# A graph network in two layers: one-hots of the second layer over each tile's own 16 nodes, and three tiles of a chunk picked as columns in both layers

## The chip, the cores and the metric

The kernel runs on one core of a Trainium2 chip. The metric is the device time of one execution in microseconds (us), the median of several.

## The reference

200,000 edges with a source, a destination (sorted), 64 attributes and one of 16 types join 12,500 nodes of 64 values. Layer 1 sends each edge's source row through the matrix of its type and sums the results by destination. Layer 2 is a message network with two small dense layers and a mean by destination.

```
def layer0(x, w, src, dst, etypes):
    h = x[src]
    msg = sum((h * (etypes == r)[:, None]) @ w[r] for r in range(16))
    return segment_sum(msg, dst, 12500)

def layer1(x, e, W1m, b1m, W2m, b2m, W1u, b1u, W2u, b2u, src, dst):
    h = silu(concat([e, x[src], x[dst]], -1) @ W1m + b1m)
    mean = segment_mean(h @ W2m + b2m, dst)
    return silu(concat([x, mean], -1) @ W1u + b1u) @ W2u + b2u

x = layernorm(x + layer0(x, ...)); x = layernorm(x + layer1(x, ...))
```

## The kernel before, in words

**Tiles.** The edges are cut into 1,563 tiles of 128 edges, 8 tiles (`T`) to a group, 196 groups (`NG`), and 4 groups (`U`) to a chunk, 49 chunks (`NC`). An edge stands on a partition. Since edges are sorted by destination, the destinations of a tile lie within 16 nodes (`WT`), those of a group within 128 (`W`); at the start the kernel checks this on the data and takes the branch `fits > 0` that is described here, else a general one.

**Getting the source rows.** In both layers GpSimd gathers the source rows of a tile from DRAM by an indirect DMA (line 540; from `x_rows` in layer 1 and from `p_tab` in layer 2), with a list `idx` that VectorE copies (line 838) when the tile buffer of four groups before has been read. Of the 32 tiles of a chunk, the last two (`BY_1`, `BY_2`) are not gathered. Their rows are picked as columns: `columns` holds the node values transposed in SBUF (x on partitions 0 to 63, p on 64 to 127), and for each of the 256 edges ScalarE (lines 632 and 678; 44 of 64 in each group in layer 1, 36 of 64 in layer 2) or VectorE (lines 937 and 1063; 20 and 28) copies one column of 64 floats at an address from a register to `picked`. VectorE does it as an addition of `zero`, in SBUF, on bytes. The registers are loaded 16 at a time (line 374) from rows of `lists`, which SyncE loads for each chunk (line 426). TensorE transposes the picked columns back by a product with the identity.

**Layer 1** for a group: VectorE makes one-hots of 16 nodes times 8 types for each edge (line 386), splits the rows in two by the type's half (line 859), TensorE multiplies them into sums by type and node (line 1218), and VectorE adds these to a ring (line 966). Eight groups later a chunk's sums go through the 16 matrices (line 1153); `middle` normalizes the new node values and stores, for each node, p (its part of the message as a source) to `p_tab`, q (its part as a destination, with the bias) to `q_tab`, and more. `split` writes q as a sum of three bfloat16 numbers (lines 908 to 915).

**Layer 2** for a group: VectorE makes one-hots of each edge over the group's 128 nodes (line 386), TensorE transposes them (line 1279) into PSUM, ScalarE copies them to SBUF (line 670). TensorE then sums into one bank `pre` the products of the edge attributes (line 1266) and, for each tile, the three parts of q: transposed one-hots times 128 rows of `q_tab`, which SyncE loads with one DMA a group (line 494). VectorE adds the gathered p (line 1084), ScalarE takes silu (line 684), TensorE sums by destination with the one-hots (line 1138), and VectorE adds the sums to a ring (line 1075). Ten groups later the node part runs for a chunk.

**Order.** There is no scheduler: each engine runs its own program, `pipeline`, a loop unrolled over 16 groups, whose step k does the stages for groups k, k-1, k-2 and so on. They meet at semaphores. GpSimd's program is nothing but: wait for the list of the group, then issue its gathers.

Of the kernel before, what the change touches and what calls it, by code (L numbers as in the profile page):

```python
# [8 lines left out]
I32 = mybir.dt.int32  # L9
# [17 lines left out]
BY_1, BY_2 = 2, 2  # L27
BY_ENGINE = max(BY_1, BY_2)
ACT_1, DVE_1 = 44, 20
ACT_2, DVE_2 = 36, 28  # L30
# [48 lines left out]
def gnn_kernel(nc, x_rows, x_t, src_tab, dst_tab, type_tab, src_rows, edge_t, w_rel, w_msg1, b_msg1,  # L79
# [19 lines left out]
    q_tab = nc.dram_tensor("q_tab", (NP, 3 * D), BF16).ap()  # L99

    with ExitStack() as ctx:
# [11 lines left out]
        lists = sb("lists", [P, max(NT, U * BY_ENGINE * P, NG * (H + 2) + 256)], I32)  # L113
# [17 lines left out]
        picked = sb("picked", [P, 2, BY_ENGINE * P])  # L131
        xs = sb("xs", [D1, 2 * P])
        p_st = sb("p_st", [P, 2, D])
        q_f = sb("q_f", [P, 2, D])
        q_st = sb("q_st", [P, 2, 3, D], BF16)
# [11 lines left out]
        ident_bf = sb("ident_bf", [P, P], BF16)  # L147
# [15 lines left out]
        oh_t = agg_1[:, 4128:4128 + GE].bitcast(BF16).rearrange("p (u e) -> p u e", u=2)  # L163
        q_gat = agg_1[:, 5152:5152 + 768].bitcast(BF16).rearrange("p (t k f) -> p t k f", t=T, k=3)
# [10 lines left out]
        roff_i = lists[32:33, 0:NG * H]  # L175
        base_i = lists[32:33, NG * H:NG * (H + 1)]
        eoff_i = lists[32:33, NG * (H + 1):NG * (H + 2)]
        rows_i = lists[D:D1, 0:U * BY_ENGINE * P].rearrange("p (u e) -> p u e", u=U)
# [15 lines left out]
        tb_c, d_1, t_off = spare(NT), spare(NT), spare(NT)  # L194
# [5 lines left out]
        hot_bf = onehot_1.bitcast(BF16)  # L200
# [5 lines left out]
        row_at = [picked[0:ROWS, k, :].bitcast(I32) for k in range(2)]  # L206
        qwin = apart_1[:, 0:384].bitcast(BF16).rearrange("p (u f) -> p u f", u=U)
        pre_u = apart_1[:, 384:384 + 2 * D].rearrange("p (b f) -> p b f", b=2)
        fin = apart_1[:, 512:512 + 2 * D].rearrange("p (b f) -> p b f", b=2)
# [10 lines left out]
        oh_ps = [bank[6][:, :].bitcast(BF16), bank[7][:, :].bitcast(BF16)]  # L220
# [10 lines left out]
        s_eye_bf = sem("s_eye_bf")  # L231
# [38 lines left out]
        m_split = sem("m_split")  # L270
        m_clear = sem("m_clear")
# [61 lines left out]
        N_SUM = 4  # L333
# [36 lines left out]
        def node_values(eng, t, before, count, of, first_at):  # L370
            start = BY_ENGINE * P - U * of + t.slot * of + before
            for first in range(start, start + count, LOADED):
                n = min(LOADED, start + count - first)
                _, at_ = nc.values_load_multi_w_load_instructions(  # L374
                    rows_i[0:1, t.place // U, first:first + n], engines=[eng.engine], min_val=first_at,
# [9 lines left out]
        def window_onehot(eng, out_ap, d_ap):  # L385
            return eng.tensor_tensor(  # L386
                out_ap.rearrange("p (t w) -> p t w", t=T),
                iota[:, 0:W].rearrange("p (a w) -> p a w", a=1).to_broadcast([P, T, W]),
                d_ap.rearrange("p (t a) -> p t a", a=1).to_broadcast([P, T, W]), ALU.is_equal)

        def hot_half(t, j):
            first = (t.slot * GE + j * W) * 2
            return hot_bf[:, first:first + 2 * W].rearrange("p (w h) -> p w h", h=2)[:, :, 1]
# [11 lines left out]
        def _(sp):  # L405
# [19 lines left out]
            def load_rows(layer, n, slot, sem_):  # L425
                sp.dma_start(rows_i[0:1, slot, :], row_tab[layer, bass.ds(n, 1), :]).then_inc(sem_[slot], 16)

            def store_pq(t):
# [3 lines left out]
                sp.wait_ge(m_split, 4 * (t.n + 1))  # L432
                sp.dma_start(q_tab[chunk_cols(t), :].rearrange("(b p) f -> p b f", p=P),
                             q_st[:, :, :, :].rearrange("p b k f -> p b (k f)")).then_inc(m_qout, 16)
# [5 lines left out]
            sp.wait_ge(s_base, 1)  # L440
# [43 lines left out]
            with sp.If(fits > 0):  # L484
                sp.wait_ge(m_zero, NC)
                for n in range(2):
                    load_rows(1, n, n, e_rows)

                def edge_step(at):
                    if t := at(0):  # L490
# [3 lines left out]
                        sp.dma_start(qwin[:, t.slot, :], q_tab[bass.ds(base, W), :])\  # L494
                            .then_inc(e_q[t.slot], 16)
# [221 lines left out]
        def _(dve):  # L717
# [201 lines left out]
            with dve.If(fits > 0):  # L919
                dve.wait_ge(s_x, 16)  # L920

                def rel_step(at):
# [51 lines left out]
                    if t := chunk_of(at(MIDDLE + 4)):  # L974
                        split(t)
# [395 lines left out]
```

## Time and profile before

| | |
|---|---|
| median of 3 runs | 3766.29 us (3763.7 to 3773.26) |
| the profiled execution | 3765.38 us, its span 3763.5 us |
| mean granted TensorE clock | 0.734 |
| busiest engine | GpSimd (POOL), 2810.3 us, 75% |
| DMA | 181.09 MB moved, 48 GB/s |

The span is the time from the first to the last instruction of the profiled execution. Busy time leaves out register, branch and semaphore instructions. In the rows, PE is TensorE (PEld its weight loads), DVE is VectorE, ACT is ScalarE, POOL is GpSimd, SP is SyncE; a q behind a name means its queue or sequencer; L540 is line 540 of the kernel before.

### The profile page before, as it was taken

Reading aid. Unit: us, or ns where it says so; the run is one execution under the profiler, and the core shown is the slowest. Engines: PE = TensorE matmul, PEld = TensorE weight load, DVE = VectorE, ACT = ScalarE, POOL = GpSimd, SP = SyncE. Lnnn points to the kernel's source line nnn. Section 1 sums busy time; section 2 is a strip of 40 time slices with the busy share of each in tenths; the row PEclk is TensorE's granted clock in tenths of the full one; section 3 lists DMA queues with packets and bytes.
Section 4 is the critical chain, followed back from the end, with each engine's and each line's share of the span. In section 5 each row is a group of like instructions: output and inputs, shape, how many; then the busy total and the mean of one; then the engine's idle time right before and its main releaser. Section 6 shows DMA issues by size and latency. Waiting matters only on the chain.

```text
span 3763.5 us, 82805 instructions
## 1 busy us (share of the span) xinstructions
PE 2333.9 (62%) x16915; PEld 1928.4 (51%) x16916; DVE 2259.5 (60%) x12473; ACT 2229.8 (59%) x16665; POOL 2810.3 (75%) x2950
## 2 busy tenths in 40 slices
PE   3656665655666767566656566656666666656565
PEld 2444444434444444344456565656556565656564
DVE  7666676666666666666555555555555555555553
ACT  5455555555555555555266666666667676766664
POOL 7777777777777777777477777777777777777775
PEclk8676666767666667676677777777877777878787
DMA  4111111111111111111122222222222222222221
GB/s 98 31 31 32 32 31 32 31 32 32 31 32 32 31 32 31 32 32 32 27 69 62 62 63 64 60 66 59 66 60 66 59 63 62 67 59 62 62 63 38
DMA packets 194101, 181.09 MB, mean 48 GB/s; under 512 B 120684, under 2 KB 120944, under 8 KB 193520
## 3 DMA queue, kind: packets, MB, share of 16 engines
q0 software_dynamic: 93952, 96.39, 13.5%
q1 hardware_dynamic: 99488, 78.61, 7.8%
q14 instruction: 389, 3.19, 0.3%
q8 instruction: 128, 2.10, 0.2%
q10 hardware_dynamic: 144, 0.80, 0.1%
HBM read 164.25 MB, written 11.34 MB: 47 GB/s over the span
## 4 chain that ended last, share of the span: by engine, by line
POOL 67%; issue 25%; DVE 3%; DMA 2%; DVEq 1%; SPq 1%; PE 1%; POOLq 1%; ACT 0%; ACTq 0%
POOL gat L540 67%; DVE apart L859 1%; DMA gat<-x_rows,idx 1%; SPq L423 1%; DVE picked L937 1%; DVEq L374 0%; DVE agg L966 0%; DMA gat<-p_tab,idx 0%; DVEq L956 0%; PE bank L1153 0%; POOLq L61 0%; POOLq L553 0%; PE bank L1218 0%; DMA row_tab<-picked 0%; POOLq L554 0%
## 5 line engine op out<-in xcount | busy, mean ns | idle before, releaser
L540 POOL DMA_INDIRECT gat<-p_tab,idx x1467 | 1412.1, 963 | 479.3 <-issue 445.3
L540 POOL DMA_INDIRECT gat<-x_rows,idx x1437 | 1356.1, 944 | 438.5 <-issue 426.4
L632 ACT ACTIVATE picked<-columns 64x4 uint8 x8448 | 838.3, 189 | 145.1 <-issue 140.5
L678 ACT ACTIVATE picked<-columns 64x4 uint8 x6912 | 682.5, 186 | 14.3 <-issue 8.1
L1218 PE MATMUL bank<-onehot,apart 128*128 128x128 f32 x3126 | 639.7, 368 | 0.0
L1218 PEld LDWEIGHTS bank<-onehot,apart 128*128 128x128 f32 x3126 | 546.5, 263 | 130.2 <-issue 130.2
L1153 PE MATMUL bank<-agg,w_st 128*64 128x256 f32 x784 | 280.4, 536 | 363.5 <-DVE agg L966 363.5
L1138 PE MATMUL bank<-onehot,agg 128*65 128x128 f32 x3126 | 423.2, 293 | 132.7 <-ACT agg L684 132.4
L1063 DVE TENSOR_TENSOR picked<-columns,zero 64x4 uint8<-64x4 uint8 x5376 | 451.4, 174 | 59.7 <-issue 35.1
L966 DVE TENSOR_TENSOR agg<-bank,agg 128x512 f32 x392 | 271.3, 692 | 315.0 <-PE bank L1218 161.0
L1138 PEld LDWEIGHTS bank<-onehot,agg 128*65 128x65 f32 x3126 | 377.4, 150 | 144.8 <-ACT agg L684 143.5
L1084 DVE TENSOR_TENSOR agg<-bank,gat 128x512 f32<-128x512 f32 x196 | 128.4, 655 | 507.4 <-DMA gat<-p_tab,idx 462.9
L647 ACT ACTIVATE columns<-bank 64x256 f32 (+1 forms) x49 | 18.5, 378 | 698.4 <-PE bank L1190 698.4
L1153 PEld LDWEIGHTS bank<-agg,w_st 128*64 128x64 f32 x784 | 149.2, 198 | 479.1 <-DVE agg L966 371.2
L684 ACT ACTIVATE agg<-agg 128x512 f32<-128x512 f32 x196 | 123.1, 628 | 423.4 <-DVE agg L1084 422.8
L1213 PE MATMUL bank<-lists 1*128 1x512 bf16 x392 | 193.4, 493 | 240.8 <-DVE apart L859 214.6
L859 DVE TENSOR_TENSOR apart<-gat,bank 128x1024 f32<-128x1024 f32 x196 | 225.2, 1149 | 192.1 <-DMA gat<-x_rows,idx 180.0
L937 DVE TENSOR_TENSOR picked<-columns,zero 64x4 uint8<-64x4 uint8 x3840 | 305.6, 149 | 12.3 <-issue 9.4
L1266 PE MATMUL bank<-w_ea,agg 128*128 128x128 f32 x1564 | 303.6, 356 | 0.4 <-ACT agg L670 0.4
L1247 PE MATMUL bank<-w_fin,xs 65*128 65x65 f32 x196 | 53.9, 428 | 362.5 <-ACT xs L691 276.5
L1266 PEld LDWEIGHTS bank<-w_ea,agg 128*128 128x128 f32 x1564 | 272.1, 261 | 0.5 <-ACT agg L670 0.5
L386 DVE TENSOR_TENSOR onehot<-bank,dloc 128x1024 f32<-128x1024 f32 x196 | 239.1, 1220 | 33.5 <-issue 31.8
(144 smaller groups left out, 2752.3 us busy)
## 6 DMA issues: line engine op xcount, KB each, us to landing
agg<-edge_t SPq DMA_DIRECT2D x196, 256.0 KB, 2.8
gat<-p_tab,idx POOLq DMA_INDIRECT x1467
gat<-x_rows,idx POOLq DMA_INDIRECT x1437, 2.5
apart<-q_tab SPq DMA_DIRECT2D x196, 48.0 KB, 2.4
q_tab<-q_st SPq DMA_DIRECT2D x49, 96.0 KB
p_tab<-p_st SPq DMA_DIRECT2D x49, 64.0 KB
columns<-x_t SPq DMA_DIRECT2D x1, 3125.0 KB, 26.7
new_x<-apart SPq DMA_DIRECT2D x48, 64.0 KB
```

The source lines that it names most:

```text
L386: return eng.tensor_tensor(out_ap.rearrange("p (t w) -> p t w", t=T), iota[:, 0:W].rearrange("p (a w) -> p a w", a=1).to_broadcast([P, T, W]),
L540: pool.indirect_dma_start(to, None, table, bass.IndirectOffsetOnAxis(ap=index, axis=0))\
L632: ins = act.activation(as_bytes(picked[0:D, t.place // U % 2, e:e + 1]), columns[0:D, bass.ds(at_, 4)], ACT.Copy)
L678: ins = act.activation(as_bytes(picked[D:P, t.place // U % 2, e:e + 1]), columns[D:P, bass.ds(at_, 4)], ACT.Copy)
L859: return dve.tensor_tensor(to, rows.rearrange("p t (a f) -> p t a f", a=1).to_broadcast([P, n, 2, D]), side.rearrange("p t (s a) -> p t s ...
L937: ins = dve.tensor_tensor(as_bytes(picked[0:D, t.place // U % 2, e:e + 1]), columns[0:D, bass.ds(at_, 4)], as_bytes(zero[0:D, :]), ALU.add)
L966: dve.tensor_tensor(win, ps, win, ALU.add).then_inc(r_acc, 1)
L1063: ins = dve.tensor_tensor(as_bytes(picked[D:P, t.place // U % 2, e:e + 1]), columns[D:P, bass.ds(at_, 4)], as_bytes(zero[D:P, :]), ALU.add)
L1138: mm = pe.matmul(ps[0:width, 0:W], rows[:, j, 0:width], hot[:, j * W:(j + 1) * W], start=(j == 0), stop=(j == n - 1))
L1153: mm = pe.matmul(mid_ps[0:D, 0:2 * P], w_st[:, k, :], cols[:, k, :], start=(k == 0), stop=(k == HR - 1 and t.place > 0))
L1218: mm = pe.matmul(to[:, :, bass.ds(at_[j], WT)], apart[:, t.slot % 2, j, :], hot.rearrange("p (k n) -> p k n", n=WT), start=False, stop=(j ...
L1266: mm = pe.matmul(ps[:, j * D:(j + 2) * D], ea[:, slot, j // 2 * P:(j // 2 + 1) * P], w_ea[:, :], start=(j == 0), stop=stop and j == T - 2)
```

## The change

- `BY_1` and `BY_2` are 3: the last three tiles of a chunk are picked as columns, 384 edges. ScalarE picks 68 and VectorE 28 of a group's 96 in layer 1, 56 and 40 in layer 2.
- VectorE's picks add a zero from `iota` (its column 0), which is in PSUM, in place of `zero` in SBUF.
- In layer 2 an edge's one-hot covers the 16 nodes from its own tile's first one, so that a group's one-hots are 128 columns and not 1024. TensorE transposes them with one product; ScalarE copies 128 columns.
- q is stored as float32; `split` is gone. SyncE loads q with eight DMAs a group, 16 rows of 64 each, to the diagonal blocks of a cleared tile `q_near`, at places that it takes from eight more registers (`goff_i`). One float32 product of 128 x 512 gives all eight tiles' q.
- The sums by destination of layer 2 write 16 columns for each tile at an address from a register, after a product that clears the 128.
- VectorE's register loads for the ring additions are shared by two steps in layer 1 and by four in layer 2.
- The lists of picks lie elsewhere (`rows_1`, `rows_2`), and so the first one-hot of layer 1 waits for the lists to be stored, and the first lists of layer 2 wait for `q_near` to be cleared.

```
-BY_1, BY_2 = 2, 2
+BY_1, BY_2 = 3, 3
-ACT_1, DVE_1 = 44, 20
-ACT_2, DVE_2 = 36, 28
+ACT_1, DVE_1 = 68, 28
+ACT_2, DVE_2 = 56, 40
...
-    q_tab = nc.dram_tensor("q_tab", (NP, 3 * D), BF16).ap()
+    q_tab = nc.dram_tensor("q_tab", (NP, D), F32).ap()
...
+        def hot_near(t):
+            return onehot[:, t.slot, 0:T * WT]
...
-                        sp.dma_start(qwin[:, t.slot, :], q_tab[bass.ds(base, W), :])\
-                            .then_inc(e_q[t.slot], 16)
+                        _, off = nc.values_load_multi_w_load_instructions(
+                            goff_i[0:1, bass.ds(t.n * T, T)], engines=[sp.engine], min_val=0, max_val=W - WT,
+                            skip_runtime_bounds_check_because="the branch has checked them")
+                        for j in range(T):
+                            sp.dma_start(q_near[j * WT:(j + 1) * WT, t.slot, j * D:(j + 1) * D],
+                                         q_tab[bass.ds(base + off[j], WT), :]).then_inc(e_q[t.slot], 16)
...
-                        n = tiles(t) * P
-                        act.activation(oh_t[:, t.slot % 2, 0:n], oh_ps[t.slot % 2][:, 0:n], ACT.Copy)\
-                            .then_inc(e_oht, 1)
+                        act.activation(oh_t[:, t.slot % 2, :], oh_ps[t.slot % 2], ACT.Copy).then_inc(e_oht, 1)
...
-                    if t := chunk_of(at(MIDDLE + 4)):
-                        split(t)
...
-                        window_onehot(dve, onehot[:, t.slot, :], dloc_of(t.n)).then_inc(e_hot, 1)
+                        window_onehot(dve, hot_near(t), dloc_of(t.n), WT).then_inc(e_hot, 1)
...
-                                                    columns[D:P, bass.ds(at_, 4)], as_bytes(zero[D:P, :]),
+                                                    columns[D:P, bass.ds(at_, 4)], as_bytes(iota[D:P, 0:1]),
...
-                        base = dve.value_load(eoff_i[0:1, bass.ds(t.n, 1)], min_val=0, max_val=RING - 1)
                         if t.slot == 0:
+                            _, starts[:] = nc.values_load_multi_w_load_instructions(
+                                eoff_i[0:1, bass.ds(t.n, U)], engines=[dve.engine], min_val=0, max_val=RING - 1,
+                                skip_runtime_bounds_check_because="they are masked to the ring")
...
-                        for j in range(tiles(t)):
-                            o = pre[t.slot % 2][:, j * D:(j + 1) * D]
-                            for k in range(3):
-                                mm = pe.matmul(o, oh_t[:, t.slot % 2, j * P:(j + 1) * P],
-                                               qwin[:, t.slot, k * D:(k + 1) * D], start=False,
-                                               stop=(not by_engine_2(t) and j == tiles(t) - 1 and k == 2))
+                        n = tiles(t) * D
+                        mm = pe.matmul(pre[t.slot % 2][:, 0:n], oh_t[:, t.slot % 2, :], q_near[:, t.slot, 0:n],
+                                       start=False, stop=not by_engine_2(t))
...
+                        _, at_ = nc.values_load_multi_w_load_instructions(
+                            goff_i[0:1, bass.ds(t.n * T, T)], engines=[pe.engine], min_val=0, max_val=W - WT,
+                            skip_runtime_bounds_check_because="the branch has checked them")
+                        ps = seg[t.slot % 2][0:D1, 0:W]
+                        pe.matmul(ps, zero_bf[0:1, 0:D1], zero_bf[0:1, 0:W], start=True, stop=False)
+                        for j in range(tiles(t)):
+                            mm = pe.matmul(ps[:, bass.ds(at_[j], WT)], r[:, t.slot, j, :],
+                                           hot_near(t)[:, j * WT:(j + 1) * WT], start=False,
+                                           stop=(j == tiles(t) - 1))
```

## Rows read from the trace of the kernel before

**Rows 1.** The page: busy us (share of the span) xinstructions of each engine.
```profile
PE 2333.9 (62%) x16915; PEld 1928.4 (51%) x16916; DVE 2259.5 (60%) x12473; ACT 2229.8 (59%) x16665; POOL 2810.3 (75%) x2950
```

**Rows 2.** The page: the chain that ended last, shares of the span by engine.
```profile
POOL 67%; issue 25%; DVE 3%; DMA 2%; DVEq 1%; SPq 1%; PE 1%; POOLq 1%; ACT 0%; ACTq 0%
```

**Rows 3.** Groups by line, the gathers: busy us, mean ns, idle before.
```profile
L540 POOL DMA_INDIRECT gat<-p_tab,idx x1467 | 1412.1, 963 | 479.3 <-issue 445.3 <-DVE idx L838 34.0
L540 POOL DMA_INDIRECT gat<-x_rows,idx x1437 | 1356.1, 944 | 438.5 <-issue 426.4 <-DVE idx L838 12.1
```

**Rows 4.** Windows, layer 1 and layer 2: us, busy of each engine, clock, DMA.
```profile
core 0: us, PE busy (x) PEld busy (x) DVE busy (x) ACT busy (x) POOL busy (x), PEclk, DMA share, GB/s
79.56:1846.00 1766.44, 1121.68 (x4912) 794.15 (x4911) 1184.17 (x5497) 953.05 (x8450) 1335.31 (x1415) 0.68 0.16 32
1900.00:3730.00 1830.00, 1137.82 (x11592) 1076.95 (x11589) 976.64 (x6559) 1194.77 (x7687) 1389.97 (x1444) 0.78 0.27 62
```

**Rows 5.** Waits, 100 to 1800 us (layer 1): us in total, times, longest.
```profile
DVE apart L859 <- DMA gat<-x_rows,idx: 163.2, 103, 3.7
DVE agg L966 <- PE bank L1218: 152.0, 122, 3.5
```

**Rows 6.** Waits, 2000 to 3600 us (layer 2).
```profile
DVE agg L1084 <- DMA gat<-p_tab,idx: 391.8, 115, 5.4
```

**Rows 7.** Groups by line: picks, copy of one-hots, one-hots, one step of the split.
```profile
L632 ACT ACTIVATE picked<-columns 64x4 uint8 x8448 | 838.3, 189 | 145.1 <-issue 140.5
L678 ACT ACTIVATE picked<-columns 64x4 uint8 x6912 | 682.5, 186 | 14.3 <-issue 8.1
L1063 DVE TENSOR_TENSOR picked<-columns,zero 64x4 uint8<-64x4 uint8 x5376 | 451.4, 174 | 59.7 <-issue 35.1
L937 DVE TENSOR_TENSOR picked<-columns,zero 64x4 uint8<-64x4 uint8 x3840 | 305.6, 149 | 12.3 <-issue 9.4
L386 DVE TENSOR_TENSOR onehot<-bank,dloc 128x1024 f32<-128x1024 f32 x196 | 239.1, 1220 | 33.5 <-issue 31.8 <-PE bank L1138 0.9
L670 ACT ACTIVATE agg<-bank 128x1024 bf16<-128x1024 bf16 x196 | 197.5, 1008 | 89.2 <-PE bank L1279 89.2
L910 DVE TENSOR_TENSOR q_f<-q_f,q_st 128x128 f32<-128x128 f32 x49 | 14.7, 300 | 1.7
```

**Rows 8.** Timeline in layer 2: start us, us, engine, line, what.
```profile
2529.72 0.29 DVE L1083 COPY agg<-bank 128x128 f32<-128x128 f32 x1
2529.93 0.55 DVE L1084 TENSOR_TENSOR agg<-bank,gat 128x384 f32<-128x384 f32 x1
...
2530.76 1.23 DVE L386 TENSOR_TENSOR onehot<-bank,dloc 128x1024 f32<-128x1024 f32 x1
...
2531.52 0.94 POOL L540 DMA_INDIRECT gat<-p_tab,idx  x1 [0.30 <-issue]
...
2532.16 2.43 DVE L1063 TENSOR_TENSOR picked<-columns,zero 64x4 uint8<-64x4 uint8 x28 [0.17 <-issue]
2532.77 1.18 POOL L540 DMA_INDIRECT gat<-p_tab,idx  x1 [0.30 <-issue]
2534.25 1.02 POOL L540 DMA_INDIRECT gat<-p_tab,idx  x1 [0.30 <-issue]
```

**Rows 9.** Timeline in layer 1.
```profile
738.57 1.58 DVE L937 TENSOR_TENSOR picked<-columns,zero 64x4 uint8<-64x4 uint8 x20
...
738.93 0.94 POOL L540 DMA_INDIRECT gat<-x_rows,idx  x1 [0.30 <-issue]
```

**Rows 10.** Timeline of SyncE's DMA issues in layer 2.
```profile
2523.95 0.33 SPq L468 DMA_DIRECT2D agg<-edge_t  x1
2525.13 0.33 SPq L494 DMA_DIRECT2D apart<-q_tab  x1
2525.75 0.28 SPq L426 DMA_DIRECT2D lists<-row_tab  x1
```

**Rows 11.** Waits of SyncE, 2000 to 3600 us.
```profile
SPq L468 <- PE bank L1291: 1040.3, 119, 15.6
SPq L468 <- PE bank L1299: 121.4, 42, 3.8
```

More of the change, by code:

```diff
@@ L368, in gnn_kernel, with node_values @@
         LOADS_2 = max((NG - 1) // LAP * LAP // U + 1, NC - 2)
-        def node_values(eng, t, before, count, of, first_at):
-            start = BY_ENGINE * P - U * of + t.slot * of + before
+        def node_values(eng, t, rows, before, count, of, first_at):
+            start = t.slot * of + before
             for first in range(start, start + count, LOADED):
@@ L374, in node_values @@
                 _, at_ = nc.values_load_multi_w_load_instructions(
-                    rows_i[0:1, t.place // U, first:first + n], engines=[eng.engine], min_val=first_at,
+                    rows[0:1, t.place // U, first:first + n], engines=[eng.engine], min_val=first_at,
                     max_val=first_at + 4 * (N - 1), skip_runtime_bounds_check_because="they are places of nodes")
@@ L425, in load_rows @@
             def load_rows(layer, n, slot, sem_):
[L426 removed]
+                rows, width = ((rows_1, BY_1 * P), (rows_2, BY_2 * P))[layer]
+                sp.dma_start(rows[0:1, slot, :], row_tab[layer, bass.ds(n, 1), BY_ENGINE * P - width:])\
+                    .then_inc(sem_[slot], 16)
             def store_pq(t):
@@ L935, in rel_step @@
                             dve.sem_inc(dve_turns, 1)
-                        for e, at_ in node_values(dve, t, ACT_1, DVE_1, ACT_1 + DVE_1, COLUMNS_AT):
-                            ins = dve.tensor_tensor(as_bytes(picked[0:D, t.place // U % 2, e:e + 1]),
-                                                    columns[0:D, bass.ds(at_, 4)], as_bytes(zero[0:D, :]),
+                        for e, at_ in node_values(dve, t, rows_1, ACT_1, DVE_1, ACT_1 + DVE_1, COLUMNS_AT):
+                            ins = dve.tensor_tensor(as_bytes(picked_1[:, t.place // U % 2, e:e + 1]),
+                                                    columns[0:D, bass.ds(at_, 4)], as_bytes(iota[0:D, 0:1]),
                                                     ALU.add)
@@ L955, in rel_step @@
                     if t := at(2):
-                        _, at_ = nc.values_load_multi_w_load_instructions(
-                            roff_i[0:1, bass.ds(t.n * H, H)], engines=[dve.engine], min_val=0, max_val=RING - 1,
-                            skip_runtime_bounds_check_because="they are masked to the ring")
+                        if t.slot % 2 == 0:
+                            _, starts[:] = nc.values_load_multi_w_load_instructions(
+                                roff_i[0:1, bass.ds(t.n * H, 2 * H)], engines=[dve.engine], min_val=0,
+                                max_val=RING - 1, skip_runtime_bounds_check_because="they are masked to the ring")
+                        at_ = starts[t.slot % 2 * H:][:H]
                         if t.slot == 0:
@@ L1073, in edge_step @@
                         wait_from(dve, e_acc, t, 1)
-                        win = ring[:, bass.ds(base, W)]
+                        win = ring[:, bass.ds(starts[t.slot], W)]
                         dve.tensor_tensor(win, seg[t.slot % 2][0:D1, 0:W], win, ALU.add).then_inc(e_acc, 1)
```

134 lines of the change are left out of this document (60 added, 74 removed).

## The prediction

> **What bounds the kernel now.** I read the page from the top: busy times, then the chain of work that ended last, then the groups of instructions, then the waits, and last the timeline where an operation had to be priced. GpSimd, the engine that issues the gathers, is busy 75% and no other engine over 62% [rows 1]. The chain [rows 2] says what that means: 67% of it is the gather line and 25% "issue", the gap in front of each gather, in which GpSimd waited for nothing. So 92% of the span is one engine issuing one gather after another. The groups give the rate [rows 3]. In layer 1 a gather and its gap take (1356.1 + 438.5) / 1437 = 1.249 us. In layer 2, without the 34.0 us that GpSimd waited for lists (nearly all of it at the change of layer), they take (1412.1 + 445.3) / 1467 = 1.266 us. The gap is the same; the gather itself is 963 ns long and not 944.
>
> A chunk (four groups, 32 tiles of 128 edges) costs 30 gathers, 37.5 us in layer 1. The other engines work in its shadow: in the two long stretches of [rows 4] VectorE is busy 67% and 53%, ScalarE 54% and 65%, TensorE 63% and 62%. VectorE even waits for gathers to land, 163.2 us in 1700 us of layer 1 [rows 5] and 391.8 us in 1600 us of layer 2 [rows 6]. So what counts is the number of gathers, the time of one, and whether another engine now needs more than a chunk's 29 gathers, 29 x 1.249 = 36.2 us.
>
> **Part 1: one gather fewer in a chunk.** The third tile picked by the engines takes away a gather in 47 chunks of layer 1 and in 48 of layer 2 (the first or last chunks are not picked). 47 x 1.249 = 58.7 us and 48 x 1.249 = 60.0 us go, 118.7 us together. Nothing of a gather itself changes: 128 rows of 64 floats from the same two tables.
>
> **Part 2: the second operand of VectorE's picks moves to PSUM.** This can touch the 19 ns. In [rows 8] a gather that starts under a run of 28 picks of layer 2 takes 1.18 us, the next 1.02 us; one that starts under the one-hot, whose column numbers are in PSUM, takes 0.94 us. In [rows 9] a gather of layer 1 under the same kind of picks takes 0.94 us. So, as far as these rows go, the picks on partitions 64 to 127 lengthen gathers and the others do not. All of it is 1467 x (0.963 - 0.944) = 27.9 us. Bounds: if the operand is the cause, all 27.9 us go. If it is not, the 5,376 picks of layer 2 become 48 x 160 = 7,680, and the excess grows to at most 27.9 x 7680 / 5376 = 39.9 us, a loss of 12.0 us. I take the full gain, because the operations of VectorE that read one operand from PSUM leave the gathers at 0.94 us in [rows 8]. The Trainium skill (SBUF — State Buffer, § Who interferes with whom) says the same with a reason: a VectorE instruction with two SBUF inputs contends with a GpSimd instruction that reads SBUF, one with a single SBUF input does not. The trace agrees with it in layer 2 and disagrees in layer 1, where picks with two SBUF inputs leave a gather at 0.94 us; so it carries the chance and not the sum.
>
> **Part 3: what is added to engines in the shadow, at nothing as long as a chunk stays under 36.2 us.**
> - ScalarE, layer 1: 24 more picks in each of 4 groups. A pick costs 838.3 / 8448 = 0.099 us of busy time [rows 7], so 9.5 us. The stretch of layer 1 holds 1766.4 / 37.5 = 47.1 chunks with 953.1 / 47.1 = 20.2 us of work each. Sum 29.7 us, and some 3 us for the gaps before its register loads and at the end of a loop turn: 33 us of 36.2.
> - ScalarE, layer 2: 20 more picks a group, 80 x 0.099 = 7.9 us; the copy of the transposed one-hots shrinks from 1024 columns (1.008 us, [rows 7]) to 128. Its new price is not in the trace; it lies between an eighth of that, 0.13 us, and all of it. I take 0.3 us, near the lower end, as an eighth of the columns is left; that is -2.8 us (at the upper end nothing, and 2.8 us less to spare). With 1194.8 us in 1830 / 38.0 = 48.2 chunks, 24.8 us now, 29.9 us then.
> - VectorE, layer 1: 32 more picks of 305.6 / 3840 = 0.080 us, 2.6 us; the four operations of the split of q (0.30 us one of them, [rows 7]) leave, about 1.1 us; half of the register loads before the ring additions leave, not counted. It now waits 163.2 / 45.4 = 3.6 us in a chunk for gathers [rows 5]. 1.25 of these go with the gather and 1.5 with the work: 0.9 us stay, beside 3.3 us (152.0 / 45.4) in which it waits for TensorE and which more picks in front of that wait fill. This is the tightest place of the change. Each us that it would lack costs 47 us.
> - VectorE, layer 2: 48 picks more, 48 x 0.084 = 4.0 us, against one-hots of 16 in place of 128 columns, 1.22 us to some 0.2, -4.1 us. Nothing.
> - TensorE, layer 2: 24 bfloat16 products and 8 transposes of a group become one f32 product of 128 x 512 and one transpose, and the sums get 16 columns in place of 128. It sheds work; its lower granted clock, if that falls, is bounded by 23.6 us of busy time a chunk now.
> - SyncE, layer 2: the one load of q becomes eight loads of 16 rows, with eight more register values. It waits for TensorE 1161.7 us in 1600 us [rows 11], so its work is 438 us in 168 groups, 2.6 us a group. Two DMAs follow each other 1.18 us apart with a register load between them and 0.62 us apart without [rows 10]. Lower end: 7 x 0.62 + 0.6 for the longer register load, 7.5 us a group. Upper end: 7 x 1.18 + 1.2 = 9.5, so 12.1 us. A group has 9.05 us. I take the lower end, since the eight share one register load: hidden, with 1.5 us to spare. What is late if not: q of a group, then TensorE's product, VectorE's sum, and the list for the gathers.
>
> At the start the preparation gets one conversion and loses one subtraction of like length, and the first 32 gathers run over it; at the change of layer the split's last four operations leave and clearing of the q tiles comes, behind the first four lists. Zero, within 2 us either way.
>
> **Sum**, against the profiled execution's own 3765.4 us: 3765.4 - 118.7 - 27.9 = 3618.8 us. The median of the runs is 0.9 us above that execution; I say 3619.
>
> **Rivals.**
> - *The gathers stay long.* The operand was not the cause. Then 3765.4 - 118.7 = 3646.7 us, and up to 3658.7 if the excess grows with the picks. For it: layer 1 has the same operand pair and no excess, so the partition half matters too. Against it: PSUM readers do no harm in the same half. This is also the case in which that part of the change does nothing.
> - *Layer 1 becomes VectorE's.* The 0.9 us are not there, because a wait grows with the shorter chunk: at 0.5 us lacking, 47 x 0.5 = 24 us on top, about 3643 us.
> - *A pick from PSUM is slow (the other side).* 112 picks a chunk in layer 1 lie on the engine with 0.9 us to spare, or 4.2 with all of its wait for TensorE; I take 2. If a pick costs x more, layer 1's chunk grows by 112x - 2 us; from x = 0.045 us on, the 146.6 us of gain are eaten (47 x 3.1 us). If picks no longer overlapped, each would take its whole 0.149 us [rows 7] in place of 0.080: x = 0.069 us, the chunk 5.7 us too long, +268 us on 3619: 3887 us. Against it: a copy of 128 columns from PSUM and the next instruction start 0.21 us apart [rows 8]; at the one-hot's 1.22 us for 1024 columns the 128 are 0.15 us, which leaves 0.06 us, no more than a pick's price. The Trainium skill (VectorE: DVE Perf Modes, § The TRN2 errata) speaks for this rival: it gives an operation 58 cycles beside its elements from SBUF and 120 from PSUM. The 0.21 us do not bear it out.
> - *SyncE becomes the bound in layer 2.* It decides from (9.05 - 2.6 - 0.6) / 7 = 0.84 us a DMA; at the upper end 196 x 3.05 = 598 us, 4217 us.
>
> **How the numbers follow.** Everything hidden and gathers at 0.944 us: 0.60, with a range of its own of 3612 to 3627. Gathers stay long: 0.19. VectorE short in layer 1 by a little: 0.09. Slow picks: 0.06. SyncE: 0.06. The predicted time is the first case's. The range must leave out no more than 0.2: from 3608 (the first case and 10 us from loads and tails that I set to zero) to 3662 (the long gathers' upper end and 3 us). Faster by over 0.3% (11 us, about what a measurement of this kernel can tell from no change): the first three cases, 0.88. Within it: 0.02, a small part of the last two. Slower: 0.10.
>
> **What the changed profile would show.** 1390 gathers from x by list and 1419 from p, with gaps as before; the second group at about 944 ns (right) or 963 and more (wrong). The chain again over 90% GpSimd and issue; if it holds VectorE's picks or its adds in layer 1, or SyncE's loads in layer 2, part 3 is wrong. VectorE's wait for gathers in layer 1 shrunk to about 1 us a chunk but there. Picks of VectorE still 0.07 to 0.08 us apart. SyncE still waiting for TensorE in layer 2. The prediction is wrong if GpSimd waits for lists (its wait for VectorE's copy of the indices) anywhere but at the start and between the layers.

## The result, and the profile after

The kernel after takes 3623.28 us (median of 4 runs, 3621.94 to 3627.28), beside 3769.04 us of the kernel before on the same chip: a ratio of 0.9616, 95% interval 0.9599 to 0.9632. The prediction was 3619. The profiled execution has a span of 3621.5 us.

The page of the kernel after: busy us and share of the span of each engine, and under it the chain that ended last.

```profile
PE 2371.7 (65%) x11637; PEld 1729.0 (48%) x11638; DVE 2303.6 (64%) x16118; ACT 2923.9 (81%) x25112; POOL 2690.9 (74%) x2855
...
POOL 67%; issue 25%; DVE 2%; ACT 2%; PE 1%; SPq 1%; DMA 1%; POOLq 1%; DVEq 0%; ACTq 0%
```

The busiest engine is now ScalarE, 81%, and still the chain is 92% GpSimd and its gaps, as in [rows 2]. The share of busy time doesn't name the bound; the chain does.

Groups by line of the kernel after: the gathers, ScalarE's picks of the two layers, VectorE's picks of the two layers, then the small one-hot of layer 2 and its copy.

```profile
L545 POOL DMA_INDIRECT gat<-p_tab,idx x1419 | 1339.0, 944 | 464.7 <-issue 429.0 <-DVE idx L844 35.7
L545 POOL DMA_INDIRECT gat<-x_rows,idx x1390 | 1311.5, 944 | 429.7 <-issue 422.1 <-DVE idx L844 7.6
L636 ACT ACTIVATE picked<-columns 64x4 uint8 x13056 | 1303.4, 190 | 159.4 <-issue 153.6
L680 ACT ACTIVATE apart<-columns 64x4 uint8 x10752 | 1057.6, 186 | 72.5 <-issue 68.9
L1059 DVE TENSOR_TENSOR apart<-columns,bank 64x4 uint8<-64x4 uint8 x7680 | 644.9, 191 | 261.3 <-issue 260.0
L933 DVE TENSOR_TENSOR picked<-columns,bank 64x4 uint8<-64x4 uint8 x5376 | 401.3, 144 | 33.7 <-issue 16.6
L385 DVE TENSOR_TENSOR onehot<-bank,dloc 128x128 f32<-128x128 f32 x196 | 56.1, 286 | 60.9 <-issue 35.1 <-PE bank L1302 25.2
L673 ACT ACTIVATE agg<-bank 128x128 f32<-128x128 f32 x196 | 51.7, 264 | 56.5 <-PE bank L1274 43.6 <-PE bank L1282 8.6 <-issue 4.3
```

Against [rows 3]: 47 and 48 gathers fewer, and 944 ns where layer 2 had 963. The time that GpSimd waited for lists is 35.7 us in layer 2 and 7.6 us in layer 1, nearly all of it at the start and between the layers, as before. A pick of VectorE costs 401.3 / 5376 = 0.075 us in layer 1 (0.080 in [rows 7]) and 0.084 in layer 2 (0.084).

Windows over the two layers of the kernel after: us, busy time of each engine, clock, DMA share.

```profile
79.56:1780.00 1700.44, 1149.30 (x5003) 816.57 (x5001) 1222.24 (x6812) 1422.30 (x13103) 1285.25 (x1363) 0.67 0.16 31
1850.00:3590.00 1740.00, 1151.51 (x6341) 864.30 (x6341) 980.24 (x8813) 1422.86 (x11480) 1315.10 (x1394) 0.64 0.27 62
```

ScalarE works 1422.30 / 47.0 = 30.3 us in a chunk of layer 1 and 1422.86 / 48.2 = 29.5 us in one of layer 2. TensorE's granted clock in layer 2 is 0.64 where [rows 4] had 0.78, so nearer to its lower level (1.2 GHz is 0.5); in the same rows its matmuls fell from 11,592 to 6,341, and its busy time is 23.9 us a chunk where it was 23.6.

Waits of VectorE in layer 1 (100 to 1700 us), then the waits of layer 2 (1900 to 3500 us) for a gather, and for SyncE: us in total, times, longest.

```profile
DVE agg L964 <- PE bank L1214: 197.3, 133, 4.4
DVE apart L865 <- DMA gat<-x_rows,idx: 60.7, 43, 2.5
...
DVE agg L1082 <- DMA gat<-p_tab,idx: 107.6, 52, 3.3
...
SPq L468 <- PE bank L1282: 381.7, 97, 6.7
```

VectorE still waits for gathers, 60.7 us in layer 1 where [rows 5] had 163.2 in a slightly longer stretch: 60.7 / 44.2 chunks = 1.4 us a chunk. SyncE still waits for TensorE, so its work is (1600 - 381.7) / 177 groups = 6.9 us a group of 9.05.

**Where the 142.0 us of span come from**, by the gathers in the two traces (before, after): the first gather by a list starts at 54.6 and 57.6 us (+3.0); layer 1, from there to the end of its last gather, takes 1793.7 and 1734.8 us (-58.9); the change of layer 32.5 and 32.4 us; layer 2, from the start of its first gather to the end of its last, 1859.0 and 1771.3 us (-87.7); from there to the end of the span are 23.7 and 25.4 us (+1.7). The sum gave 58.7 for layer 1 and 60.0 + 27.9 = 87.9 for layer 2. The 4.6 us that it is off lie at the two ends.

The start in the kernel after, timelines of GpSimd and of VectorE: start us, us, engine, line, what.

```profile
50.26 0.94 POOL L545 DMA_INDIRECT gat<-x_rows,src_i  x1 [0.30 <-issue]
57.60 0.94 POOL L545 DMA_INDIRECT gat<-x_rows,idx  x1 [6.39 <-DVE idx L844]
```
```profile
49.43 1.18 DVE L933 TENSOR_TENSOR picked<-columns,bank 64x4 uint8<-64x4 uint8 x16 [2.47 <-issue]
50.87 0.91 DVE L933 TENSOR_TENSOR picked<-columns,bank 64x4 uint8<-64x4 uint8 x12 [0.26 <-issue]
...
53.10 1.18 DVE L933 TENSOR_TENSOR picked<-columns,bank 64x4 uint8<-64x4 uint8 x16
54.54 0.91 DVE L933 TENSOR_TENSOR picked<-columns,bank 64x4 uint8<-64x4 uint8 x12 [0.26 <-issue]
55.37 1.21 DVE L865 TENSOR_TENSOR apart<-gat,bank 128x1024 f32<-128x1024 f32 x1
56.62 0.17 DVE L844 COPY idx<-src_i 128x8 int32<-128x8 int32 x1
```

The last gather without a list ends at 51.2 us. The first list is written at 56.62, behind 56 picks for groups 4 and 5 (40 before the change), so GpSimd stands for 6.39 us. But the added picks are not where the 3.0 us come from. The next rows have VectorE's test whether the data fit, with which its preparation ends, before and after, and between them the first list of the kernel before:

```profile
40.01 0.28 DVE L800 TENSOR_REDUCE fits_f<-bank 1x1 f32<-1x128 f32 x1 [0.56 <-PE bank L1126]
53.39 0.40 DVE L838 COPY idx<-src_i 128x8 int32<-128x8 int32 x1
...
43.03 0.28 DVE L803 TENSOR_REDUCE fits_f<-bank 1x1 f32<-1x128 f32 x1 [0.55 <-PE bank L1122]
```

From the test to the first list it is 13.4 us before and 13.6 after: 16 more picks and their gaps stand there, but a subtraction of 1.73 us (L829) has gone from it. The test itself comes 3.0 us later. VectorE's preparation begins 2.3 us later (its first conversion of the destinations starts at 13.73 us where it was 11.44, after a wait for their load), and it holds one conversion more, 0.97 us (L786). Why the load is late was not tried; the test stands at 40.0 and 40.3 us in the traces of the kernel before and of e2, at 42.7 to 43.9 in those of the kernel after, e1 and e11 to e14, and in between with only one of the two parts: 41.5 in e4, 41.6 and 42.8 in e5 and e10.

### The profile page after: what moved, and what is told of

Its sections match the earlier page's. It is cut to its first block, busy times and chain, and to the rows that moved or that the text cites. A ratio compares the mean times of both kernels' runs of the same rounds, so it can differ in the third digit from the quotient of the medians.

```text
span 3621.5 us, 90359 instructions
## 1 busy us (share of the span) xinstructions
PE 2371.7 (65%) x11637; PEld 1729.0 (48%) x11638; DVE 2303.6 (64%) x16118; ACT 2923.9 (81%) x25112; POOL 2690.9 (74%) x2855
## 4 chain that ended last, share of the span: by engine, by line
POOL 67%; issue 25%; DVE 2%; ACT 2%; PE 1%; SPq 1%; DMA 1%; POOLq 1%; DVEq 0%; ACTq 0%
POOL gat L545 67%; ACT apart L680 1%; SPq L421 1%; DVE picked L933 1%; DMA gat<-p_tab,idx 0%; DVEq L373 0%; DVE apart L1059 0%; DVE apart L865 0%; DVE agg L964 0%; PE bank L1149 0%; DMA row_tab<-onehot 0%; DVE agg L1082 0%; POOLq L558 0%; POOLq L61 0%; PE bank L1255 0%
## 5 line engine op out<-in xcount | busy, mean ns | idle before, releaser
L545 POOL DMA_INDIRECT gat<-p_tab,idx x1419 | 1339.0, 944 | 464.7 <-issue 429.0
L636 ACT ACTIVATE picked<-columns 64x4 uint8 x13056 | 1303.4, 190 | 159.4 <-issue 153.6
L680 ACT ACTIVATE apart<-columns 64x4 uint8 x10752 | 1057.6, 186 | 72.5 <-issue 68.9
L1059 DVE TENSOR_TENSOR apart<-columns,bank 64x4 uint8<-64x4 uint8 x7680 | 644.9, 191 | 261.3 <-issue 260.0
L933 DVE TENSOR_TENSOR picked<-columns,bank 64x4 uint8<-64x4 uint8 x5376 | 401.3, 144 | 33.7 <-issue 16.6
L1262 PEld LDWEIGHTS bank<-w_ea,agg 128*128 128x128 f32 x1564 | 329.8, 309 | 4.4 <-ACT agg L673 3.8
L1282 PE MATMUL bank<-agg 128*128 128x512 f32 x392 | 313.0, 894 | 0.0
L1302 PE MATMUL bank<-onehot,agg 128*65 128x16 f32 x3126 | 292.3, 238 | 0.0
L1302 PEld LDWEIGHTS bank<-onehot,agg 128*65 128x65 f32 x3126 | 272.3, 180 | 18.2
L385 DVE TENSOR_TENSOR onehot<-bank,key 128x1024 f32<-128x1024 f32 x196 | 237.6, 1212 | 25.4 <-issue 25.0
```

The lines of the kernel that those rows point to most:

```text
L385: return eng.tensor_tensor(out_ap.rearrange("p (t w) -> p t w", t=T), iota[:, 0:width].rearrange("p (a w) -> p a w", a=1).to_broadcast([P, ...
L545: pool.indirect_dma_start(to, None, table, bass.IndirectOffsetOnAxis(ap=index, axis=0))\
L636: ins = act.activation(as_bytes(picked_1[:, t.place // U % 2, e:e + 1]), columns[0:D, bass.ds(at_, 4)], ACT.Copy)
L680: ins = act.activation(as_bytes(picked_2[D:P, t.place // U % 2, e:e + 1]), columns[D:P, bass.ds(at_, 4)], ACT.Copy)
L933: ins = dve.tensor_tensor(as_bytes(picked_1[:, t.place // U % 2, e:e + 1]), columns[0:D, bass.ds(at_, 4)], as_bytes(iota[0:D, 0:1]), ALU.add)
L1059: ins = dve.tensor_tensor(as_bytes(picked_2[D:P, t.place // U % 2, e:e + 1]), columns[D:P, bass.ds(at_, 4)], as_bytes(iota[D:P, 0:1]), ALU ...
```

## Experiments

Every time is the median of 4 or 5 runs, except for e8 and e9, which ran once each. The kernel before took 3768.9 to 3772.5 us beside them, and each ratio is to the kernel before on the same chip. The times side by side, by what each has of the three parts:

| kernel | tiles picked a chunk | second operand | layer 2 | us | ratio to before |
|---|---|---|---|---|---|
| before | 2 | SBUF | 128-column one-hots, split q | 3769.0 | 1 |
| e2 | 2 | PSUM | the same | 3737.9 | 0.9914 (0.9897 to 0.9931) |
| e4 | 2 | PSUM | 16-node one-hots | 3737.7 | 0.9911 (0.9894 to 0.9928) |
| e5 | 3 | SBUF | 128-column one-hots, split q | 3708.1 | 0.9836 (0.9817 to 0.9856) |
| e10 | 3 | PSUM | the same | 3697.1 | 0.9799 (0.9783 to 0.9815) |
| e1 | 3 | SBUF | 16-node one-hots | 3672.5 | 0.9744 (0.9726 to 0.9763) |
| after | 3 | PSUM | 16-node one-hots | 3623.3 | 0.9616 (0.9599 to 0.9632) |

**e1: is it the operand?** The kernel after, with the operand of the picks back in SBUF:
```diff
-as_bytes(iota[0:D, 0:1])      # layer 1, PSUM
+as_bytes(zero[0:D, :])        # SBUF
-as_bytes(iota[D:P, 0:1])      # layer 2
+as_bytes(zero[D:P, :])
```


> The changed kernel with VectorE's picks adding zero from SBUF again, in both layers. Theory A (the SBUF operand lengthens layer 2's gathers): the p_tab gathers go back from 944 ns to between 963 ns and 972 ns, 27 to 40 us more, 3650 to 3663 us; layer 1's stay at 944 ns. Theory B (the reworked layer 2 - narrower one-hots, other products, other DMAs - took the excess away): 944 ns in both layers and 3623 us, no change.

Measured: 3672.49 us, 49.2 us over the kernel after. The groups of gathers in its trace:
```profile
L545 POOL DMA_INDIRECT gat<-p_tab,idx x1419 | 1386.3, 977 | 463.3 <-issue 422.2 <-DVE idx L844 41.1
L545 POOL DMA_INDIRECT gat<-x_rows,idx x1390 | 1311.8, 944 | 430.1 <-issue 422.7 <-DVE idx L844 7.4
```
The operand it is. The gathers of layer 2 last 977 ns, those of layer 1 944 with the same operand. The excess is 1419 x 0.033 = 46.8 us, 6.1 ns for each of 7,680 picks, where before it was 27.9 / 5376 = 5.2 ns. My bound had let it grow with the number of picks alone, to 39.9 us, so both the 977 ns and the time lie above what I expected of theory A (972 ns, 3663 us).

**e2: the operand alone.** The kernel before, with the reverse edit.


> The kernel before, with only the operand moved to PSUM. Theory A: the p_tab gathers fall from 963 ns to 944 ns, 28 us less, 3741 us. Theory B: 963 ns still, 3769 us.

Measured: 3737.88 us, 31.2 us less than before. Its gathers of layer 2:
```profile
L540 POOL DMA_INDIRECT gat<-p_tab,idx x1467 | 1384.3, 944 | 478.7 <-issue 444.9 <-DVE idx L838 33.8
```
The term of -27.9 us is right. It is not the largest part of what one could have had without the rework of layer 2: the third tile alone gives 60.9 us (e5, below).

**e4: the rework of layer 2 alone.** The kernel after with two tiles a chunk:
```diff
-BY_1, BY_2 = 3, 3
+BY_1, BY_2 = 2, 2
-ACT_1, DVE_1 = 68, 28
-ACT_2, DVE_2 = 56, 40
+ACT_1, DVE_1 = 44, 20
+ACT_2, DVE_2 = 36, 28
```


> The changed kernel with two picked tiles a chunk in place of three (44 and 20, 36 and 28 columns a group), all else as changed. If the rework of layer 2 is hidden behind the gathers: 95 gathers more, 3623 + 118.7 = 3742 us, GpSimd without waits for lists. If the rework gave time of its own, below 3738 us; if the third tile had cost more than its gathers gave because an engine had run out, below 3742 us as well, and then GpSimd's waits in the changed kernel would show it, which they do not.

Measured: 3737.69 us, as e2, and 4.3 us under the 3742 that I expected. With two tiles, narrow one-hots and one product of q give back nothing: they lie in the shadow of the gathers. From here to the kernel after the third tile brings 114.4 us of the 118.7 in the sum. In the traces its two layers are 58.6 and 59.8 us shorter, 118.4 together, as the sum has it. Of what is missing the traces show 2.4 us: in e4 the first gather by a list starts at 52.45 us, 5.2 earlier than in the kernel after, and the change of layer takes 2.8 us more. From the test to the first list e4 takes 9.6 us, so in that stretch the third tile costs 4.0 us, as much as the rework had given (3.8). The end is as long as in the kernel after, so the 1.7 us there don't come from the third tile.

**e5 and e10: the third tile without the rework.** e5 is the kernel before with three tiles (the edit above in reverse); e10 also has the PSUM operand.


> The kernel before, with only three picked tiles a chunk in both layers (wide one-hots, split of q and the SBUF operand kept). Theory C (the third tile needs nothing else, all else is hidden): 118.7 us less and the excess of the gathers 12 us more, 3662 us. Theory D (ScalarE in layer 2 has no room without the narrower copy: 24.8 us of work a chunk and 7.9 us of picks make 32.7 us, and 3 us of gaps and waits, against 36.2 us): layer 2's chunk is 1 to 3 us longer than its gathers, 3700 to 3800 us, and GpSimd waits for lists or ScalarE has no idle time left.

> The kernel before with three picked tiles and the operand in PSUM: what the rework of layer 2 is worth beside the two. If it is only room (theory D of the run with three tiles alone), gathers at 944 ns, and layer 2 about 18 us longer than its 1419 gathers, because the wide copy and one-hots stay: 3625 to 3650 us. If the lengthened gathers and picks were what used up the room there, no wait for lists beyond the start and the change of layer, and 3623 us, as with the whole change.

Measured: 3708.09 and 3697.13 us. The gathers of layer 2, first of e5, then of e10:
```profile
L540 POOL DMA_INDIRECT gat<-p_tab,idx x1419 | 1398.3, 985 | 485.6 <-issue 415.9 <-DVE idx L838 69.7
```
```profile
L540 POOL DMA_INDIRECT gat<-p_tab,idx x1419 | 1338.8, 943 | 533.7 <-issue 402.6 <-DVE idx L838 131.1
```
e5 lies in the range of its theory D, that ScalarE has no room. e10 missed what I expected, 3650 us at most. The operand takes 59.5 us off the gathers (985 to 943 ns), but GpSimd's wait for lists grows from 69.7 to 131.1 us, and the time falls by 11.0 us only: layer 2 has another bound, and gathers that are done sooner wait for it. So the rework, worth nothing with two tiles, is worth 3697.1 - 3623.3 = 73.8 us with three (69 by the two ratios, since e10 ran on another chip). Its worth is room. On which engine, e11 to e13 ask.

**e11 to e13: whose room?** The kernel after, with work added back in layer 2 that nothing uses: in e11 on VectorE, in e12 on ScalarE, in e13 on both.
```diff
+                        if at(PRE):
+                            window_onehot(dve, extra_d[:, :], dloc_of(t.n), 96)
                         window_onehot(dve, hot_near(t), dloc_of(t.n), WT).then_inc(e_hot, 1)
...
+                        act.activation(extra_a[:, t.slot % 2, :], key[:, 0:640], ACT.Copy)
                         act.activation(oh_t[:, t.slot % 2, :], oh_ps[t.slot % 2], ACT.Copy).then_inc(e_oht, 1)
```


> The kernel after, with one more VectorE instruction a group in layer 2: a one-hot of 128x768 written where nobody reads it, ahead of the group's own 128x128 one-hot. By the rows (128x1024 takes 1.215 us, 128x128 0.286) it should take about 0.93 us, as much as the change saves VectorE there, 3.7 us of each 36.1 us chunk. Theory A (the room that the rework of layer 2 made is VectorE's): 40 us or more slower, 3663 or above, with GpSimd waiting for lists in layer 2. Theory B (it is ScalarE's): the same as the kernel after, 3619 to 3632. Theory C (neither engine was full; a chunk is held by a loop that goes through ScalarE's picks, TensorE, VectorE's picks and the node block, so each engine's saving shortens it): a part of the 74 us that lie between the kernel after and the one with three tiles without the rework, 3630 to 3660.

> The kernel after, with one more ScalarE instruction a group in layer 2: a copy of 128x640 written where nobody reads it, ahead of the copy of the transposed one-hot. It should take some 0.7 us, about what the change saves ScalarE there (the 128x1024 copy took 1.008 us, the 128x128 one takes 0.264). ScalarE would be busy 29.6 + 2.9 = 32.5 us of each 36.1 us chunk; in layer 1 it is busy 33 of 36.1 and no gather waits. Theory A (VectorE's room): 3619 to 3632. Theory B (ScalarE's): 40 us or more slower, 3663 or above. Theory C (a loop through both): 3630 to 3660.

> The kernel after, with both of those instructions a group in layer 2. What it still has of the rework is TensorE's part (one product of 512 columns and eight products of 16 columns a group instead of 24 and 8 of 128) and the eight small loads. Theories A and B: as the slower of the two runs with one instruction. Theory C: more than the sum of the two, 3650 to 3700, and the rest to 3697.1 us is TensorE's part of the loop.

Measured: e11 3622.40 us (3621.37 to 3625.20), e12 3664.76 (3662.93 to 3673.52), e13 3663.71 (3662.64 to 3667.26). The added VectorE instruction took 0.953 us a group and cost nothing; the added ScalarE instruction took 0.725 us a group and cost 41.5 us, with or without the other. As far as the added work goes it is ScalarE's room; the loop through both engines is out. GpSimd's waits for lists in layer 2 (1900 to 3500 us), of the kernel after and of e12:
```profile
POOL gat L545 <- DVE idx L844: 3.0, 10, 0.3
...
POOL gat L546 <- DVE idx L846: 57.3, 70, 2.3
```

Why 2.9 us a chunk were too much for an engine that is busy 29.5 of 36.1 us: ScalarE's waits for TensorE in layer 2 (1900 to 3500 us), of the kernel after and then of e12.
```profile
ACT sq L606 <- PE bank L1257: 88.1, 42, 2.1
...
ACT agg L673 <- PE bank L1274: 40.8, 43, 1.0
...
ACT apart L622 <- PE bank L1250: 32.7, 42, 0.8
...
ACT agg L673 <- PE bank L1282: 8.6, 7, 1.3
```
```profile
ACT sq L607 <- PE bank L1259: 88.1, 42, 2.1
...
ACT agg L674 <- PE bank L1276: 39.7, 42, 1.0
ACT apart L623 <- PE bank L1252: 31.9, 41, 0.8
...
ACT agg L674 <- PE bank L1284: 8.9, 7, 1.4
```
These waits did not shrink when ScalarE got more to do; the gaps in front of its picks did, from 57.3 to 18.4 us. In two of the three places (L606 and L622, 120.8 of the 170.2 us) ScalarE hands a small product to TensorE and needs the answer for its next step, so it stands for TensorE's time each time; the third (L673) is the wait for the transposed one-hots, about once a chunk. They are occupied time: 170.2 us in 1600 / 36.13 = 44.3 chunks, 3.8 us a chunk. Windows of the same stretch in e12, all engines:
```profile
1900.00:3500.00 1600.00, 1011.45 (x5596) 756.71 (x5595) 876.14 (x7962) 1386.32 (x10509) 1182.10 (x1253) 0.65 0.26 60
```
The pace of e12's layer 2 is read from ScalarE's silu, once a group: 37.6 us a chunk from the first few on, where the kernel after has 36.2. GpSimd doesn't show this at first. It starts the layer ahead, and its gathers go at 36.2 us a chunk for 21 chunks; then the lead is used up, and they go at 37.6. So the 41.5 us are 1.4 us in each of 28 chunks. In the stretch shown ScalarE is busy 1386.3 / 42.5 = 32.6 us of each chunk and waits for TensorE 168.6 / 42.5 = 4.0, which leaves 1.0 us for the gaps around register loads and loop turns: it is full. The chain of e12 that ended last, shares of its span by engine, says the same, where the kernel after has 2% of ScalarE:
```profile
POOL 35%; ACT 29%; issue 18%; PE 7%; DVE 5%; ACTq 3%; SPq 1%; DVEq 1%; DMA 0%; POOLq 0%
```
In the kernel after it is 30.0 + 3.8, so ScalarE has about 2.3 us to spare less those gaps, some 1.3, and not the 6.2 us that my account of busy time gave. Of its busy time 2.6 us a chunk are two loads of the activation table (88 of 1.283 us in the stretch), one before the square root and one before the silu that follows it, nearly as much as e12 adds.

In e10 a chunk of ScalarE takes 38.3 us, and the gathers keep their 36.2 for 16 chunks. ScalarE is busy 33.1 us of it and waits for TensorE 4.4, 2.0 of them for the eight transposes. The remaining 32 us between e12 and e10 are thus 0.7 us a chunk and a shorter lead, and ScalarE is full there too. That TensorE's longer steps in front of ScalarE make them is argued from these waits (0.4 us a chunk more), was not tried by itself, and is not all of it, as ScalarE's own busy time is 0.5 us more.

**e7: a fourth tile in layer 2.** The kernel after with BY_2 = 4 and 64 picks a group on each of the two engines.


> The changed kernel with a fourth picked tile in layer 2 (64 and 64 columns a group), layer 1 as changed. 48 gathers less give 60 us if all else stays hidden: 3563 us. A chunk then has 28 gathers, 35.0 us. ScalarE's 29.6 us of work a chunk become 32.8; VectorE's 20.4 us and 5.4 us of gaps before its picks become 28.5 and about 7, 35.5 us. So I expect VectorE at the limit: 3563 to 3620 us, with GpSimd waiting for lists in layer 2. Slower than 3623 us would mean that the waits in the chain of a group add to VectorE's work rather than overlap.

Measured: 3854.56 us, ratio 1.0224 (1.0202 to 1.0246), a miss. Waits in its layer 2:
```profile
DVE apart L1059 <- issue: 335.5, 628, 1.2
...
POOL gat L545 <- DVE idx L844: 260.0, 118, 4.2
...
ACT agg L686 <- DVE agg L1082: 88.2, 50, 2.3
ACT sq L606 <- PE bank L1257: 79.7, 38, 2.1
```
From the sixth chunk on a chunk takes 41.6 us, though its 28 gathers need 35. VectorE is busy 1105.7 / 38.5 = 28.7 us of it and stands 335.5 / 38.5 = 8.7 us in front of picks ("issue", where the addresses of the next picks are loaded into registers), 37.4 us where I expected 35.5. ScalarE is busy 33.5 us, waits 4.0 us for TensorE, and now also 2.3 us for VectorE. Either engine has more to do than the gathers take, and they wait for each other on top; by the sign that I had named, the waits in the chain of a group add to the work. Which wait makes up how much was not tried. In the kernel after, the gap in front of VectorE's picks was 238.6 us in the same stretch; in e11 the extra instruction ahead of the picks took most of it up (99.2 us over the whole execution were left of 260.0), so it mostly fills time in which VectorE had stood idle.

**e8 and e9: does the half of the partitions matter?** The kernel before, with 12 more byte additions of two SBUF operands a group in layer 1: in e8 on partitions 64 to 127, in e9 on 0 to 63.
```diff
+                        for k in range(12):
+                            dve.tensor_tensor(as_bytes(extra[D:P, k:k + 1]), as_bytes(ident[D:P, k:k + 1]),
+                                              as_bytes(zero[D:P, :]), ALU.add)     # e9: 0:D
```


> The kernel before with 12 more byte additions for each group of layer 1 on VectorE, of the picks' form, both inputs in SBUF, on partitions 64 to 127, into a tile that nothing reads (2352 in all). Theory P (the upper partitions make the contention): at the 5 to 7.6 ns for a pick seen in layer 2, 12 to 18 us of excess, so layer 1's gathers go from 944 ns to 952 to 957 ns. Theory L (something else in layer 2 makes it: the other table, the edge loads, the source tile): 944 ns. The time alone says little, since VectorE's room in layer 1 is 3.6 us a chunk and these take 3.5 us.

> The same 12 additions a group on partitions 0 to 63. Both theories: layer 1's gathers stay at 944 ns. If they lengthen here too, the number of two-input operations in SBUF counts and not where they lie.

Measured: 3815.27 and 3811.55 us. The gathers of layer 1, of e8 and of e9:
```profile
L541 POOL DMA_INDIRECT gat<-x_rows,idx x1437 | 1373.8, 956 | 450.2 <-issue 407.0 <-DVE idx L839 43.2
```
```profile
L541 POOL DMA_INDIRECT gat<-x_rows,idx x1437 | 1356.6, 944 | 464.3 <-issue 409.0 <-DVE idx L839 55.3
```
On the upper half 2,352 additions lengthen the gathers by 1373.8 - 1356.1 = 17.7 us, 7.5 ns each; on the lower half by 0.5 us. So it takes both, two SBUF operands and the upper partitions. What makes the excess differ from kernel to kernel (6.1 ns a pick in e1, 7.6 in e5, with the same picks) stays open. Both kernels are slower than the one before beside them, by 43 and 39 us, for another reason: the 12 additions use up VectorE's room in layer 1. Its waits for gathers, 163.2 us in [rows 5], no longer show, and the lists come late. In the traces layer 1 is 28.4 and 26.4 us longer, the change of layer 14.9 and 13.1 us and layer 2 6.1 and 5.5 us; the first gather by a list starts within 0.3 us of where it did. In e8 the longer gathers mostly fill what e9 spends in waiting.

**e14: the start.** The kernel after, with the picks of groups 4 and 5 held until the first list is written.
```diff
                     if is_picked(t := at(-U)):
+                        if isinstance(t.n, int) and t.n < U + 2:
+                            held.append(t)
+                        else:
+                            picks_1(t)
...
                         put_idx(t.n + U, t.slot, r_idx)
+                        while held:
+                            picks_1(held.pop(0))
```


> The kernel after, with VectorE's first 56 picks of layer 1 (groups 4 and 5) held back until the list of group 4 is written. In the kernel after that list waits behind them: GpSimd's first gather by a list starts at 57.60 us, its last one without a list ends at 51.2. Theory: the 3.0 us that the start lost against my sum come from these picks; the first gather by a list then starts at 51.5 to 53 and the time is 3617 to 3620. Rival: the picks are then late for the products of group 4, and VectorE's lists fall behind in the second chunk: 3622 to 3628.

Measured: 3619.90 us (3617.02 to 3621.97), ratio 0.9597 (0.9584 to 0.9611). GpSimd's timeline at the start:
```profile
51.12 0.94 POOL L545 DMA_INDIRECT gat<-x_rows,src_i  x1 [0.30 <-issue]
52.37 0.94 POOL L545 DMA_INDIRECT gat<-x_rows,idx  x1 [0.30 <-issue]
```
The first gather by a list starts at 52.37 us with no wait. Nothing falls behind later. The trace shows the 5.2 us; the medians differ by 3.4, which the intervals of the two ratios don't tell apart. Its median is the lowest of all. It shows that the picks can be taken out of the way of the first list. It doesn't show that they are the 3.0 us of my theory: it takes all 56 away and gains more than was lost, and the rows above put the 3.0 us ahead of the picks.

## Why the prediction was right, and where it was off

- **Part 1, the gathers** (-118.7 us): right, 118.4 us between the layers of e4 and of the kernel after, with the step of 1.249 us unchanged (114.4 us in the times).
- **Part 2, the operand** (-27.9 us, bounds +12.0): right, 31.2 us in e2 with the gathers at 944 ns. The rival "the gathers stay long" is out (e1). Its upper end, 3658.7 us, was too low: with three tiles the excess is 46.8 us (e1, 3672.5 us), and 58.2 in e5, since it is not in proportion to the picks. The Trainium skill's rule (SBUF — State Buffer, § Who interferes with whom), that a VectorE instruction with two SBUF inputs contends with a GpSimd instruction that reads SBUF, fits what the byte additions do here on partitions 64 to 127 (7.5 ns an addition in e8) and not what they do on 0 to 63 (0.2 ns in e9).
- **Part 3, what lies in the shadow** (0): right in sum. ScalarE's work was 30.3 and 29.5 us a chunk (29.7 and 29.9 predicted, gaps apart), the copy 0.264 us (0.3), VectorE's wait for gathers in layer 1 1.4 us a chunk (0.9). SyncE's work was 6.9 us a group (7.5), its eight loads 3.88 us. What I had wrong is ScalarE's reserve in layer 2: I set busy time against the chunk, and left out its 3.8 us of waits for TensorE. It didn't change the sum, but it made me miss e10. It also makes one bound of the prediction wrong: I had put a copy that stays at its old price down as costing nothing but 2.8 us of spare time. e12 adds as much to ScalarE, and that costs 41.5 us.
- **The start and the end** ("zero, within 2 us either way"): the term that was mis-sized, +3.0 and +1.7 us. At the start the preparation ends 3.0 us later, 2.3 of them because it begins later, which I had not looked for. The subtraction that I set against the added conversion stands behind the test; there it is balanced by the third tile's picks and their gaps, which I had left out. That these two cancel is luck. And the first 32 gathers don't run over all of it: they end at 51.2 us, and GpSimd stands for 6.39 us (e14 takes this wait away). The cause of the 1.7 us at the end was not looked for; e4 has them too.
- **The rivals from the other side**: a pick with its operand in PSUM took 0.075 us in layer 1, less than the 0.080 before, so the slow pick's x was negative; the 120 cycles that the Trainium skill (VectorE: DVE Perf Modes, § The TRN2 errata) gives for a PSUM source do not show between picks that follow each other. SyncE's loads came 3.88 / 8 = 0.49 us apart, well under the 0.84 at which they decide; what stands between the load of the edges and the first of them, register loads included, grew from 1.2 to 1.4 us to 2.2 to 2.6 us, so the 7.5 was near for two errors of opposite sign.

The rework of layer 2, which I had put down as "hidden, at nothing", is hidden only once it is made. Without it the same third tile and operand give 3697 us. A sum made against the kernel before doesn't show this, since it prices the change as a whole.

## What to carry to other kernels

Where one engine sets the pace, first count its instructions, then look whether a neighbour lengthens each of them: here one operand moved from SBUF to PSUM was worth 31 us in the old kernel and 49 us in the new one, and only 11 us in between (e5 to e10), where another engine held the stage. Set against the pace of a stage an engine's busy time and its waits for answers that it needs for its own next step, as these do not shrink when it gets more to do. Read the pace of a stage late in it: an engine with a head start, as GpSimd here, can hide for nearly half of the stage that another one is too slow. A saving that measures as nothing can still be what makes the next step possible, so try parts in the company they are meant for.

## What the runs showed of the hardware

- Byte additions of VectorE with two SBUF operands lengthen a GpSimd gather's issue only from partitions 64 to 127: 7.5 ns an addition in e8, 5.2 to 7.6 ns a pick in layer 2 (before, e1, e5), 0.2 ns from partitions 0 to 63 (e9). With one operand in PSUM nothing is seen in either half (944 ns).
- SyncE issues eight loads of 4 KB, whose addresses are in registers loaded together, in 3.88 us, 0.49 us each. From one DMA to the next it had taken 1.18 us with a register load between them and 0.62 without [rows 10].
- A 0.953 us instruction ahead of VectorE's picks was free (e11): the gaps in front of the picks, where the engine waits for nothing but the loads of registers, fell from 260.0 to 99.2 us.
- ScalarE loads its activation table in 1.283 us, twice a chunk in layer 2, where silu and square root follow each other (88 loads in 1600 us of the kernel after).
